# A four-layer graph network on one core: first loads split over two queues, ELU's negative part made by ScalarE, new order of work

### Which function is being tuned?

```python
def _L0(x, adj, wq, bq, wk, bk, wv, bv, wo, bo):            # 4 heads of 32
    q, k, v = (x @ w.T + b, split into heads, for the three)
    scores = einsum('bhnd,bhmd->bhnm', q, k) / sqrt(32)
    scores = where(adj == 0, -inf, scores)
    return merge_heads(softmax(scores) @ v) @ wo.T + bo
def _L1(x, W, a, adj):                                       # one head, additive scores
    h = x @ W;  e = leaky_relu(s1[:, :, None] + s2[:, None, :], 0.2)
    return softmax(e + (1 - adj) * -1e9) @ h
def _L2(x, adj, prior=adj, W, a_src, a_dst, beta, W_out):    # 8 heads of 16, as _L1 with a prior
    ...
    return h @ W_out.T
def _gat(inp, mask, W, a):                                   # as _L1, then ELU
    return elu(softmax(e) @ h)
def _L3(x, adj, ...):
    r = relu(x @ mlp1_w + mlp1_b)                            # 256 wide
    out = elu(_gat(relu(r), None, W_fc, a_fc)) + r
    r2 = relu(out @ mlp2_w + mlp2_b)                         # 128 wide
    out = elu(_gat(relu(r2), adj, W_hand, a_hand)) + r2
    return relu(out)
x = layernorm(x + _L0(...)); x = layernorm(x + _L1(...)); x = layernorm(x + _L2(...)); x = layernorm(x + _L3(...))
```

### What does the change do?

x of graph 0 is loaded first on SyncE's queue; wq, wk, wv and their biases are loaded on ScalarE's queue; wo, W_out and bias_o come later. adj is loaded in four parts, with a semaphore and a mask addition for each. The transposes of weights become turns. The rows of layer 2 leave in one DMA instead of four. GpSimd's clamps are gone: a column of -1 (or the negated weight) beside the denominator's column gives a second, negated denominator, and ScalarE makes `Relu(-v)` from the same bank right behind `v`; the first exponential has scale -1. The orders of all engines and the banks are new. The number of dummy turns `Z0` goes from 102 to 90, and that of the first dummy products from 12 to 4.

```diff
-WARM_UP = 12
+WARM_UP = 4
     "pe":
-        "a0b0c0d00000e0e000Z0a1b1Z0c100d1Z0f0f0f0f0e0f0g0f0f0f0e0f0f0g0f0f0e1f0f0g0f0f0e1g0h0f1f1i0f1f1e1f1f1"
+        "Z0a0Z010b0c0d0e0e0Z0Z0Z0Z0Z0Z0f0a1f020f0Z0f0e0g0b1c1d1Z0Z0Z0Z0Z0Z0Z0f0f000000000f0f0e0g0f0f0f0f0e1f0"
...
     "sp":
-        "0010a0a1a2a3f0g0g0g0g0g0g0g0a4f1g0g1g1g1g1g1g1g1g1a5f2g2g2g2g2g2g2g2a6g2f3g3g3g3g3g3g3g3g3a7l0f4g4g4"
+        "a0001000a1300000a2a3f0a4g0g0g0g0g0g0g0g0f1g1a5g1g1g1g1g1g1g1f2a6g2g2g2g2g2g2g2g2f3g3g3a7g3g3g3g3g3g3"
...
-            def adj_load(g, k):
-                sp.dma_start(adj_i, adj.rearrange("(p c) n -> p c n", c=C)).then_inc(signal["adj_in"], 16)
+            def adj_load(g, c):
+                sp.dma_start(adj_i[:, c, :], adj_v[:, c, :]).then_inc(signal[f"adj_in{c}"], 16)
...
-                for q in range(0, P, BLOCK):
-                    sp.dma_start(g.of(line2)[:, q:q + BLOCK], turned2[q:q + BLOCK, :]).then_inc(signal["l2_rows"], 16)
+                sp.dma_start(g.of(line2).rearrange("r (q s) -> q r s", s=BLOCK), turned2[:, :]).then_inc(signal["l2_rows"], 16)
...
+            def proj_load(g, k):
+                loaded = signal["proj_in"]
+                for n, key in (("wq", "L0_gnn_wq"), ("wk", "L0_gnn_wk")):
+                    act.dma_start(rawf[:, RAW[n] * D:(RAW[n] + 1) * D], w[key]).then_inc(loaded, 16)
+                act.dma_start(bias_q[:, :], w["L0_gnn_bq"].rearrange("(p o) -> p o", o=1)).then_inc(loaded, 16)
+                act.dma_start(bias_k[:, :], w["L0_gnn_bk"].rearrange("(p o) -> p o", o=1)).then_inc(loaded, 16)
+                act.dma_start(rawf[:, RAW["wv"] * D:(RAW["wv"] + 1) * D], w["L0_gnn_wv"]).then_inc(loaded, 16)
+                act.dma_start(bias_v[:, :], everywhere(w["L0_gnn_bv"], D)).then_inc(loaded, 16)
+                act.preload_act_table_set("natural_log_exp_and_others")
...
-                    last = pe.matmul(ps[:, 0:HID + 1], gat["l3"]["P"][:, j, c * P:(c + 1) * P], g.of(t3)[:, j, 2:3 + HID],
+                    last = pe.matmul(ps[:, 0:HID + 2], gat["l3"]["P"][:, j, c * P:(c + 1) * P], g.of(t3)[:, j, 2:4 + HID],
...
-                act.activation(v3[:, c, :], ps("l3_o", g, c)[:, 0:HID], ACT.Copy, scale=gat["l3"]["rden"][:, c:c + 1])\
-                    .then_inc(emptied("l3_o", g, c), 1)
+                o, q = ps("l3_o", g, c)[:, 0:HID], gat["l3"]["rden"]
+                act.activation(v3[:, c, :], o, ACT.Copy, scale=q[:, c, 0:1])
+                act.activation(e3[:, c, :], o, ACT.Relu, scale=q[:, c, 1:2]).then_inc(emptied("l3_o", g, c), 1)
...
-                    act.wait_ge(*sig(n + "_min", g, 1))
-                    act.activation(e[:, :, :], e[:, :, :], ACT.Exp).then_inc(signal[n + "_ea"], 1)
+                    for c in range(parts):
+                        act.wait_ge(*took(n + "_o", g, c))
+                    act.activation(e[:, :, :], e[:, :, :], ACT.Exp, scale=-1.0).then_inc(signal[n + "_ea"], 1)
...
-            def below_zero(n, v, e, ready):
-                def f(g, k):
-                    ready(g)
-                    for c in range(C):
-                        for q in range(0, e.shape[2], P):
-                            last = pool.tensor_scalar(e[:, c, q:q + P], v(g)[:, c, q:q + P], 0.0, None, ALU.min)
-                    last.then_inc(signal[n + "_min"], 1)
-                return f
```

More of the change, by code:

```diff
@@ new lines @@
+        "FbqeActdreBcjfudGbkfkfZ0lfHbCcmfvdCcwdJbJbCcnfnfCcxdZ0Z0Z0Z0teIbDcDcueofpfpfEcydydFcFcqfzdzdzdzdGcte"
+        "rfAdHcueBdZ0Z0Z0veweJcCdCdCdxeCdJcZ0Z0Z0Z0Z0Z0DdDdZ0Z0tfIcEdyeyeFdFdufzezezezeGdZ0AeZ0Z0Z0Z0tfBeHduf"
+        "Z0Z0Z0Z0Z0vfCeCeCeCewfJdJdDeDeZ0Z0Z0xfZ0Z0IdEeyfyfFeFezfzfzfzfGeZ0AfHeBfZ0Z0Z0Z0Z0Z0JeCfCfCfCfJeZ0Z0"
+        "Z0Z0Z0Z0Z0DfDfIeEfFfFfGfZ0Z0Z0HfZ0Z0Z0Z0Z0Z0JfJfZ0Z0Z0Z0Z0Z0Z0If",
+    "act":
+        "90a020b0c0d0d0e0d0e030d0e0a1e0f0b1c110d0d0e0d0e0d00000e000e0d000d0f0d0e0d0e0d0e0d0e0d0e0d0e0d1e0d1e0"
+        "d1e1d1e1d1e1d1e1d1f0e1f0e1d1e1f1e1f1d1a2d1e1d1e1g0e1b2h0c2d1i0d1e1d1i0d1f1d1e1e1d2j0d2e1d2e1d2e2e2f1"
+        "e2d2e2d2d2d2l0d2d2l0d2e2d2e2e2g1e2f2e2a3e2h1e2f2e2b3m0i1c3i1n0d2f2d2j1d2o0d2o0e2e2e2e2d3d3f2d3p0d3e3"
+        "e3e3d3e3d3l1d3d3e3g2e3e3h2e3l1d3f3d3i2e3i2e3d3f3d3e3a4e3b4f3m1c4j2d3d3r0d3e3n1e3d3o1e3o1e3f3d4p1d4r0"
+        "d4d4e4e4e4d4e4d4t0d4e4g3d4f4h3i3i3e4u0e4l2e4l2d4v0f4d4e4w0d4w0e4a5j3d4d4r1d4x0m2x0d4x0n2x0e4d4e4o2e4"
+        "o2e4f4e4b5e4c5f4y0d5r1d5p2d5d5e5e5e5e5A0g4d5d5d5A0e5A0d5t1A0h4e5B0e5C0d5d5i4e5i4d5d5a6u1r2l3l3D0v1E0"
+        "E0w1w1f5x1m3j4x1x1n3x1e5e5o3o3e5e5f5y1f5d5d5d5F0r2d5e5p3e5A1e5e5A1f5A1H0H0A1t2I0g5J0b6c6B1C1h5r3u2i5"
+        "l4i5l4v2a7D1w2w2E1E1b7x2m4x2x2d6x2d6n4d6e6o4d6o4j5e6e6d6e6y2d6c7d6p4F1e6d6r3e6e6K0e6f6f6d6d6d6d6A2H1"
+        "H1I1J1t3A2A2A2B2C2d6u3d6l5r4v3e6l5e6d6e6d6e6e6D2w3e6w3f6e6m5x3x3x3x3n5E2E2o5o5K1e6y3d7r4d7d7p5d7f6e7"
+        "A3e7d7e7d7e7d7e7g6A3e7d7h6A3i6A3e7B3e7C3i6t4d7f7d7f7d7F2d7e7e7e7a8e7j6b8f7u4d7c8d7e7d7H2e7H2e7I2d7J2"
+        "r5v4e7l6f7l6D3w4w4x4x4m6x4E3x4E3n6o6g7o6K2d8r5d8y4d8h7e8d8e8i7e8i7d8e8d8e8d8a9F3A4p6d8t5e8j7A4d8d8d8"
+        "A4d8A4e8b9e8f8u5e8B4e8C4e8v5e8l7l7H3H3f8I3f8J3c9d8d8d8d8r6e8m7e8e8e8D4w5w5f8x5x5x5x5n7E4E4o7o7y5g8K3"
+        "r6h8d9aad9i8d9e9i8F4p7d9A5d9e9j8e9d9e9d9A5e9baA5d9e9t6A5B5C5d9H4d9e9u6H4e9d9e9l8e9l8e9I4cav6J4f9d9f9"
+        "r7m8e9D5f9w6w6n8E5E5x6x6o8o8x6d9x6d9d9e9d9e9y6e9e9daF5dadar7dap8f9K4eaeaeaeadafadaabdaeadaeag9H5daA6"
+        "H5h9daA6dai9I5daA6i9eaJ5eaeaA6B6C6dar8dabbeadaeafaeadaeaeafaeaeacbj9t7faD6E6E6u7v7dbdbw7l9w7dbgal9x7"
+        "dbx7F6x7x7ebebebhaebK5dbm9r8y7dbn9dbiao9ebo9dbebiaebdbebdbfbdbdbA7dbp9A7dbjaA7dbA7dbebt8ebB7ebC7ebfb"
+        "fbebebebebfbu8laH6lav8acH6I6J6r9bcmaD7w8gbw8E7naE7hbccoax8x8x8x8iboaibK6y8dcjbdcr9dcpadcececececaddc"
+        "dcA8dcF7ecdcA8A8ect9ecA8ecB8C8dcdcdcdcH7u9H7lbbdeclbecI7ecdcecdcJ7v9rafcdcecmbecfcecD8fcw9dcw9E8nbE8"
+        "ecx9x9fcobobx9x9K7y9cdgcrahcpbicicaeddA9ddedddjcddedF8ededA9ddA9ddedddddedbeededA9ddtaddedddfdddB9H8"
+        "C9ualcH8lcedvaedI8edfdJ8ddddddrbfdddedmcededD9edwawafdncxaxaocK8ocxaxaE9E9cegdF9yarbpchdididafdeH9de"
+        "dedeAaH9eeI9eeJ9eeeeAaAadeAadejddeeetbdeeebfeecffedeBadeCaeedeubrceeldeevbeedeeeldfefeDawbwbEadeEade"
+        "mdeexbeexbnddexbdexbeeK9eeoddfoddfdfdfrcdffedfefdfefdfefefeftcefgeefybefdfdfpdhedfdfieFaieAbucdfjeAb"
+        "dfvcdfdfAbffAbBbCbHaefefHaefIaefJaleleffffefefefrdefmeDbKaffnewcwcoeoexcxcxcxcEbEbycgfrdhfpeififFbjf"
+        "ActdAcHbudHbAclfIblfAcvdJbBcCcremfnfofofDcwdwdEcEcxdxdxdxdFcreydpfKbteHcueAdAdveAdAdBdCdHcIcJcrfDdwe"
+        "weEdEdxexexexeyeFdrfKctfAeAeAeAeBeCeHdHdufIdJdvfDewfwfEeEeKdxfxfxfxfFeyfHeAfAfAfAfBfHeCfIeJeDfEfEfKe"
+        "FfHfHfIfJfKf",
@@ new lines @@
+    "dve":
+        "00a0b0b0b0b0c000b020b030b040b050c0001000b060b0a1b0b0c0b0b0b0b0c0b1b1b1b1c1d0e0b1b1b1b1c1f0b1b1g0b1h0"
+        "b1i0b1c1b1b1b1c1a2b2j0b2b2b2k0c2d1l0e1b2b2n0b2n0b2n0c2f1n0b2b2b2o0b2g1c2h1i1o0b2b2p0b2q0b2c2j1a3k1l1"
+        "b3b3b3n1r0b3n1s0c3d2t0e2n1u0b3v0b3w0b3f2X0b3n1c3g2h2i2o1b3b3b3x0o1b3c3x0b3p1x0q1b3j2x0k2a4l2b3b3c3x0"
+        "y0x0r1x0s1n2t1b4x0b4u1b4m0b4n2c4v1d3w1e3n2n2X1b4b4f3b4y0b4g3c4m0h3i3b4x1z0b4A0o2b4B0b4x1o2c4x1b4j3x1"
+        "b4k3p2l3q2b4b4c4x1n3x1C0n3y1n3d4n3e4x1r2D0x1f4E0s2b5t2b5m1b5b5c5u2v2G0w2G0y1X2g4G0h4G0b5i4b5m1b5H0b5"
+        "c5b5x2H0b5H0x2H0b5b5x2o3z1c5I0o3A1x2J0B1J0a5j4x2b5x2K0p3y2q3k4x2l4b5x2C1n4m2n4r3D1n4E1n4b5s3b5t3c5G1"
+        "L0G1M0G1G1u3v3w3d5e5X3H1O0O0y2O0m2O0H1f5x3H1g5h5P0x3P0i5H1x3a6z2x3o4Q0o4A2I1B2x3R0J1S0J1x3b6p4b6q4b6"
+        "y3K1b6x3c6j5x3C2b6k5b6l5b6r4b6m3c6s4D2t4E2n5u4n5L1v4M1w4n5T0X4U0n5G2G2b6O1y3O1b6O1b6O1b6G2c6a7G2x4b6"
+        "H2P1x4P1m3x4H2Q1H2x4z3o5H2A3b6B3b6b6c6I2R1x4o5J2S1J2x4d6p5e6q5y4x4m4x4C3T1U1K2r5b7s5b7D3t5E3b7b7c7u5"
+        "v5G3w5G3G3X5G3f6b7b7b7H3b7g6c7h6i6x5b7y4H3b7x5H3b7H3m4b7x5b7c7I3L2j6b7M2z4J3A4J3B4O2k6O2l6O2b7O2b7n6"
+        "c7x5n6P2n6P2n6d7e7x5o6Q2x5o6x5f7R2p6S2q6g7y5h7x5i7m5T2K3C4U2b8b8D4b8E4b8r6c8b8b8b8G4b8G4c8y5G4s6G4t6"
+        "a8j7L3m5M3H4u6v6w6b8X6b8k7b8l7b8O3H4c8O3z5O3n7H4O3A5n7H4B5n7x6b8n7x6o7I4x6o7J4P3b8J4b8P3x6b8Q3c8p7a9"
+        "q7x6R3d8S3e8x6y6x6f8x6g8C5m6h8K4T3i8U3r7b9b9D5b9E5b9c9b9b9b9b9G5c9s7G5t7y6G5u7G5L4m6M4v7w7j8X7H5k8l8"
+        "O4O4O4H5n8O4n8H5x7b9n8H5b9n8z6b9A6b9I5o8c9B6P4x7J5P4x7o8J5x7aap8Q4q8x7R4b9S4b9x7b9x7K5b9r8c9x7C6baD6"
+        "baE6bas8bat8cad9L5e9M5y7T4m7U4u8v8w8X8f9G6G6bag9bah9baO5baO5cabaO5i9O5baG6baG6bay7caP5x8H6P5x8H6m7x8"
+        "H6x8baH6Q5j9bababacax8R5I6S5k9x8J6l9J6dax8z7n9A7n9eaB7bbn9bbfaK6bbn9gabbhacby8iaabo9x8m8o9L6T5M6U5p9"
+        "C7bbq9bbbbD7bbE7cbO6O6O6O6bbbbbbG7bbG7r9cby8G7s9G7t9jam8bbbbbbH7u9bbkacbv9law9H7X9H7H7nanadbnaebnax9"
+        "z8oaI7A8x9J7B8oaJ7x9fbP6x9gbP6hbpaibqaQ6x9R6x9S6y9x9K7m9x9T6C8U6rajbbcD8bcE8bcsabctacckblbuavaG8waG8"
+        "bcnbXanbbcG8bcG8bcy9ccacnbH8L7nbM7bcm9bcxaH8bcH8xaH8bcO7z9O7bcO7I8obO7ccA9obJ8B9J8bcP7xaP7bcxabcccpb"
+        "qbQ7xaR7xaS7dcxaK8ecxafcT7rbU7gchcC9yaicmaD9sbE9tbubvbG9wbG9XbbdG9bdG9bdyabdadcdL8H9jcM8mabdkcbdlcbd"
+        "xbH9bdnccdH9ncbdO8bdO8bdO8bdO8cdH9xbbdnczancAaP8bdBaxbocI9P8bdocxbJ9bdJ9cdpcQ8qcxbR8ddS8edxbT8xbU8fd"
```

(137 more changed lines are left out.)

215 lines of the change are left out of this document (69 added, 146 removed), and 11 rows, old and new, of the table STAGES.

### What does the profiler show before the change?

The page is one execution under the profiler, slowest core; times in us unless marked ns, Lnnn a source line. Parts: engine busy times, 40 slices in busy tenths (PEclk is TensorE's granted clock), DMA queues, the critical chain, the costliest instruction groups (busy, mean ns, idle before and its releaser), DMA issues. The chain is left out here.

```text
span 1095.9 us, 26875 instructions
## 1 busy us (share of the span) xinstructions
PE 1028.9 (94%) x9253; PEld 770.6 (70%) x9253; DVE 925.4 (84%) x2533; ACT 727.9 (66%) x1901; POOL 376.2 (34%) x781
## 2 busy tenths in 40 slices
PE   4899989999999999999999999999999999889895
PEld 3576657777777776867777777768677778576785
DVE  2757999999899989899998999998999988877342
ACT  1797776766767777786767677777867663543522
POOL 1013413432525243343325252443433264341322
PEclk6999999999999999999999999999999999999999
DMA  5001110202020210102020201102020202020000
GB/s 125 2 11 60 54 56 20 70 20 78 22 69 21 69 32 32 58 21 79 21 76 23 69 21 65 35 30 60 21 79 11 78 13 68 12 78 20 10 1 20
DMA packets 30997, 46.82 MB, mean 43 GB/s; under 512 B 7824, under 2 KB 10128, under 8 KB 30736
## 3 DMA queue, kind: packets, MB, share of 16 engines
q1 hardware_dynamic: 30864, 45.11, 13.2%
HBM read 40.64 MB, written 4.46 MB: 41 GB/s over the span
## 5 line engine op out<-in xcount | busy, mean ns | idle before, releaser
L1207 DVE SCALAR_TENSOR_TENSOR P<-row,t2e,mask_t 128x512 f32<-128x512 f32 x512 | 358.6, 761 | 7.9 <-PE bank L605 7.0
L751 ACT ACTIVATE probs<-probs,neg_max 128x512 f32<-128x512 f32 x256 | 186.1, 729 | 16.6 <-DVE neg_max L1024 15.9
L1016 DVE CUSTOM_DVE_ANT_0 probs<-bank,mask_add 128x512 f32<-128x512 f32 x256 | 168.0, 682 | 28.7 <-PE bank L502 28.3
L761 ACT ACTIVATE probs_t<-bank 128x512 f32<-128x512 f32 x256 | 151.2, 620 | 4.5 <-PE bank L510 4.2
L510 PE MATMUL bank<-ident,probs 128*128 128x128 f32 x1024 | 144.0, 277 | 7.4 <-ACT probs L751 6.3
L510 PEld LDWEIGHTS bank<-ident,probs 128*128 128x128 f32 x1024 | 113.8, 141 | 36.9 <-ACT probs L751 25.1
L796 ACT ACTIVATE x<-x,shift_l,rstd_l 128x128 f32<-128x128 f32 x256 | 105.0, 484 | 44.7 <-POOL shift_l L1343 44.7
L1361 POOL TENSOR_TENSOR t<-t 128x128 f32<-128x128 f32 x128 | 48.7, 412 | 204.3 <-ACT t L788 204.3
L605 PE MATMUL bank<-P,GH 128*32 128x512 f32 x1024 | 116.2, 594 | 1.9 <-DVE P L1207 1.2
L650 PE MATMUL bank<-t,l_P 128*128 128x257 f32 x512 | 115.1, 383 | 1.1 <-DVE l_P L1130 1.1
L1370 POOL TENSOR_SCALAR e<-v 128x128 f32<-128x128 f32 x128 | 74.8, 611 | 113.6 <-ACT v L847 113.6
(11 more groups left out here) (168 smaller groups left out, 2016.3 us busy)
## 6 DMA issues: line engine op xcount, KB each, us to landing
row<-line SPq DMA_DIRECT2D x128, 256.0 KB, 3.5
x_in<-in_x SPq DMA_DIRECT2D x16, 256.0 KB, 2.6
out<-x SPq DMA_DIRECT2D x16, 256.0 KB, 2.1
l_P<-in_adj SPq DMA_DIRECT2D x1, 1024.0 KB, 7.5
line<-turned SPq DMA_DIRECT2D x64, 4.0 KB, 1.4
w_fc<-in_L_gnn_W_fc SPq DMA_DIRECT2D x1, 256.0 KB, 3.0
P<-in_L_gnn_a_fc SPq DMA_DIRECT2D x1, 256.0 KB, 3.6
w_cat<-in_L_gnn_W SPq DMA_DIRECT2D x2, 64.0 KB, 5.9
```

The lines of the kernel that those rows point to most:

```text
L751: act.activation(e, e, ACT.Exp, bias=neg_max[:, m:m + 1], scale=SCALE0, accum_out=g.of(den0)[:, m:m + 1])\
L761: act.activation(probs_t[c % 2][:, h, :, :].rearrange("p j n -> p (j n)"), ps("l0_t", g, m)[:, :], ACT.Copy)\
L1016: dve.tensor_tensor_reduce(probs[c % 2][:, h, :], ps("l0_s", g, m)[:, :], mask_add[:, c, :], 1.0, -3.0e38, ALU.add, ALU.max, row_max[:, m: ...
L1207: last = dve.scalar_tensor_tensor(P2[:, h % GROUP2, j, :], row(g, h)[:, :], g.of(t2e)[:, j, h:h + 1], mask_t[:, j, :], ALU.max, ALU.mult)
```

### How long did it take before?

| | before |
|---|---|
| time, median of 3 runs | 1097.34 us (1097.25 to 1097.4) |
| profiled execution: its own time, and its span | 1097.66 us, 1095.9 us |
| TensorE busy | 1028.9 us (94%), dummy products with it |
| VectorE busy | 925.4 us (84%) |
| ScalarE busy | 727.9 us (66%) |
| GpSimd busy | 376.2 us (34%) |
| TensorE's granted clock, mean | 0.985 of full speed |

### What happened to the run time?

Faster: a run takes 1.6% less time than it did.

| | before | after |
|---|---|---|
| time, median | 1097.37 us (1097.25 to 1097.4) | 1079.01 us (1077.38 to 1080.22) |
| ratio to before | | 0.9836, 95% interval 0.9823 to 0.9848 |
| profiled execution: span | 1095.9 us | 1078.4 us |
| TensorE busy, dummy products with it | 1028.9 us | 1024.1 us |
| VectorE, ScalarE, GpSimd busy | 925.4, 727.9, 376.2 us | 914.3, 771.2, 272.7 us |

A forecast was written before the change was run, and what follows sets the result against it. The prediction took TensorE to bound the middle, so gains come from the ends: 1097.3 - 10 (front) - 5 (back) = 1082 us, nothing for middle or order; range 1073 to 1093.

The forecast's parts named there:

- 10 us from the front: Start of the run: x and projection loads first bring the first exponential from 38.20 to near 18 to 20; 10 us counted.
- The middle is bound by TensorE, so a gain comes from the two ends: Middle: TensorE busy 198.22 of 200 us and nothing cheaper there, so gains come only at front and back, where it waits.
- the new order may lose or win a little; I count nothing: Whole kernel: the new order of work could cost or gain a little time; nothing was counted for it.
- this deduction: Front: of 18 us, 10 counted, for some 15 us of useful TensorE work before 38.20 and ScalarE's own pace afterwards.
- their transposes were expected at 6 to 8 us: Front: with projection loads on their own queue, the weight transposes start at 6 to 8 us instead of 10.00.
- 5 us from the last graph's clamps: Back: GpSimd's clamps of 3.96 and 1.99 us go, less two ScalarE passes of 0.47 us: 5.0 us, last graph only.
- The strongest way to slower: Middle: longer ScalarE turns hold up TensorE by 1.3 us per graph, 20 us in all, ending at 1102.
- at most 3.8 estimated: Middle: ScalarE gains at most 8 x 0.47 = 3.8 us of work per graph, 60 us in all on 728.
- 73% forecast: Whole run: ScalarE, with its added work, stays busy near 73% of the span.
- the prediction's bad case: Middle: ScalarE's longer turns delay TensorE by 1.3 us per graph, 20 us in all, for a time of 1102.
- The extra column of TensorE's products: Middle: TensorE's outputs widen by one column, taken as free.

### Why the time came out as predicted, and why most of its terms did not

The prediction was 1082 us (1073 to 1093) and the measurement 1079.01. That the sum was near is luck: it had 10 us from the front, 5 from the back and nothing from the middle and the order; the trace has 5.7 from the first 200 us, minus 4.4 in the middle, and 18.4 from the last 180 us.

**The main cause of the gain is the new order of work, at the back, together with an ELU short enough for it.** With the new ELU and the early loads on the old orders the kernel took 1096.31 us (ratio 0.9987); the new orders, with the new banks, adj in four parts and the layer 2 rows in one DMA among them, bring the other 17 us. Of these, 3 to 4 us are dummy products on TensorE that were too many: cutting the last three runs of them (16, 1 and 13 turns) to 7, 0 and 7 brought 1096.31 down to 1093.56 (ratio 0.9987 to 0.9955). The rest, 13 us by the ratios and 10.6 between the profiled executions, is put down to the order of the real work. It stays when all dummies of the back are taken out of both: the old order then took 1108.02 us (four executions near 1103, four near 1112) and the new one 1093.52.

Where it acts is read from the traces: in the last graph's layer 1. From the end of that graph's layer 0 to the start of its layer 2 the old orders take 71.8 to 72.5 us, with or without dummies, and the new ones 50.9 to 51.1, because less work of other graphs stands between (43.4 us of useful TensorE work instead of 57.5). The last graph so begins layer 2 at 946.22 instead of 957.78 us. From there to the end the changed kernel takes 132.2 us, the old orders with the fewer dummies 132.4, and the kernel before 138.1. Which turns do it was not tried on the chip, nor were the banks, adj's four parts and the single DMA of rows taken back alone.

**"The middle is bound by TensorE, so a gain comes from the two ends": right.** TensorE was busy 198.22 of 200 us there, and no kernel that was tried had less time from 200 to 900 us that was not useful than the 9.7 us of the kernel before. The step "the new order may lose or win a little; I count nothing" failed: the changed kernel lost 4.4 us from 200 to 900 us and won 18.4 behind it, which the order and the dummies made. The prediction priced one wait of the back and left the rest of it alone. The rows that would have shown more are the dummies' own by stretch: of the 195.9 us behind 900 us in the kernel before, 46.3 were dummy products and 26.7 idle. With 73 us not useful the back was the loosest part of the kernel, and it is the part that the new order shortened.

**"10 us from the front": too much, it is 5 to 7.** The first exponential was to come 18 us earlier, and 8 of these were taken off, for the 15 us of useful work that TensorE had done ahead of it and for ScalarE's pace behind it. The exponential did move as said, from 38.20 to 19.57 us, but TensorE's lead in useful work at 100 us is only 5.2 us, so the step that failed is this deduction: it had to be 13. Two runs put a price on it: the early loads on the old order brought 5.0 us (1101.26 to 1096.31), and putting x behind adj and the late weights in the changed kernel cost 6.8 us (1085.77). Part of the reason may be that the weights hardly came sooner: their transposes were expected at 6 to 8 us and ran at 9.74 (10.00 before), after a wait of 3.10 us for the broadcast of bias_v.

**"5 us from the last graph's clamps": the size was near, the condition was missing.** From the last graph's first layer 3 product to the end the changed kernel is 5.7 us shorter. But the ELU by itself, on the old orders, did not make the kernel faster: 1101.26 us, 3.9 slower than before (ratio 1.0035), and from that product to the end it took 62.5 us where it had been 62.3. The condition is that the lists let it. TensorE had 16 dummy turns, 7.31 us, in its list where the clamp had been waited for; on the old orders with the early loads, v (the ELU's result) was ready 2.2 us before they ended, and at the last graph's last sum 13 more held it up by another 2.0. Cutting them brought 3.5 us by the ratios, and 4.0 behind that product (62.5 to 58.5).

**The strongest way to slower, ScalarE's longer turns holding up TensorE in the middle by 20 us, came for a small part only.** The turns took 2.7 us per graph, against at most 3.8 estimated, and ScalarE is busy 72% of the span (73% forecast). But the middle does lose: with the ELU alone, on the old orders, the last graph's first product of layer 0 ran at 813.10 instead of 809.94 us, 3.2 us later, though graph 0's had run no later. That is of the size of the 3.9 us by which this kernel was slower, and 0.2 us per graph where the prediction's bad case had 1.3. That ScalarE's turns do it is likely and not shown: no run took them back alone. How much of the 4.4 us that the changed kernel lost in the middle is the same thing stays open. The extra column of TensorE's products was free: 383 ns at 257 and at 258 columns, 277 and 276 at 129 and 130.

**The parts are not additive, and the prediction added them.** With the clamps put back into the changed kernel it took 1159.45 us, 62 us more than the kernel before, which has the same clamps: for nine of 16 graphs the new list leaves ScalarE no turn or one between the last wide quotient and the exponential, where the old one had eight to ten for most graphs. ScalarE waited 82.5 us in all for clamps, where it had waited 10.4 in the kernel before; the whole costs 5.0 us per graph. So the ELU is worth -4 us in the old order and 80 in the new one; neither number is the ELU's own. The Trainium skill, page "Perfetto Trace Analysis", section "GPSIMD Engine Instruction", says that GpSimd's recorded spans are not to be relied on. Here ScalarE's wait in the graph looked at bears the recorded one out: 4.66 us beside a clamp of 4.36.

### What carries over to other kernels?

Where each engine runs a fixed list, price every filler and every wait in it as part of the order: here a shorter operation gained nothing while the turns that covered it stayed in, and the list tightened around it lost 80 us when it became long again. Before sizing a front or a back, subtract dummy products from TensorE's busy time in each stretch; the last 196 us of this kernel were 86% busy and 37% not useful. Measure a head start in useful work done at a later time, not in the time at which some first instruction runs.

### What did the runs show of the hardware?

Dummy products pay for themselves through the clock. With the 62 dummy turns of the back removed the changed kernel took 1093.52 us, 14.5 more; from 1000 to 1050 us TensorE was busy 39.40 us instead of 46.28 and the mean granted clock was 0.90 instead of 1.00; in the old order it was 0.78, between the full 2.4 GHz and the lower level of 1.2 GHz. The Trainium skill, page "TensorE: Matmul & The Clock Gate", section "What's actually happening", says that the slower clock is the default and activity releases it; these rows agree. Yet in the old orders one run of 16 of them was 2.2 us too long, so their number matters in both directions.

The broadcast of bias_v (64 KB over 128 partitions) was issued at 3.11 us as the last of six loads on ScalarE's queue, and TensorE's wait for it ended at 9.74; the page of the profile gives 6.6 us from its issue to its landing, while wq, wk and wv of the same size on the same queue took 3.4 to 3.8.

With the early loads on the old orders all nine loads still count on one semaphore, and the transposes of weights ran only at 12.47 us, later than before the change (10.00), although x and wq had been issued first. The profile's DMA rows show which came last: the broadcast of bias_v, issued at 3.12 us, took 9.3 us to land, and wv before it 8.5, where they had taken 2.8 and 2.2 in the kernel before; wq and wk, the first on the same queue, took 3.1 and 3.0. adj's 1 MB was issued on the other queue at 2.58 us and took 9.2 us; whether it slowed the two was not tried.
